# Two-layer attention on Trainium2: scores as three float32r products of split q and k

## The chip, the cores and the metric

One Trainium2 chip, 8 cores. Each core computes one image of the batch of 8, alone; nothing is exchanged between cores. The time is the device time of the slowest core in microseconds, as the median of several runs.

## The reference

Two attention layers follow each other on x of shape (8, 512, 32, 32), so 1024 pixels of 512 channels to an image, 8 heads of 64 channels.

```python
# layer 0, after a group norm of 32 groups: xn
qkv = jnp.einsum('oc,bct->bot', qkv_w, xn) + qkv_b[None, :, None]
qkv = qkv.reshape(b * n_heads, 3 * ch, t)
q, k, v = (qkv[:, :ch], qkv[:, ch:2 * ch], qkv[:, 2 * ch:])
weight = jnp.einsum('bct,bcs->bts', q * scale, k * scale)
weight = jax.nn.softmax(weight.astype(jnp.float32), axis=-1)
h = jnp.einsum('bts,bcs->bct', weight, v).reshape(b, c, t)
h = jnp.einsum('oc,bct->bot', proj_w, h) + proj_b[None, :, None]
out = (x2 + h) / np.sqrt(2.0)
# layer 1: the same without a norm and without the division, on the output of layer 0
```

## The kernel before

Everything is float32 in value. The linear projections use three float32r products: an operand is split into a high part, rounded to float32r, and a rest (`HI`, `LO`), and high x high, high x low and low x high are added up in PSUM. The scores (q times k) and the attention (probabilities times v) are float32 matmuls, which the trace shows as two instructions each.

A layer runs over four pairs of heads, and in a pair over eight blocks of 128 query pixels: 32 steps (`STEPS`), numbered through in the texts. In each step TensorE first issues the scores of the next block (`scores`, L334) and then the items that the table in `schedule` (L34) gives for the step: projections of q, k and v of a later pair by halves or quarters (`("q", 2, 0)` is q of pair 2, its first 512 pixels), the attention of one quarter (`("pv", pair, quarter)`, `attend`, L368) and the output projection (`("proj", ...)`, `project_out`, L384). So the items of table step n stand on TensorE behind scores n + 1; in the texts "step 15" is the stretch from scores 15 to scores 16.

Scores of one block and head fill two banks of PSUM, three such slots exist (`SLOTS`), and so scores n + 1 wait for the exponential of the first head of step n. All else goes through two small banks that alternate from item to item (`group_banks`, L73; `start_small`, L286): an item waits until the item two before it has been copied out and has signalled `small_free`.

The chain of one step and head: VectorE takes the row's maximum (`maxima`, L573, on L576), ScalarE the exponential with the row's sum (`exps`, L452, on L459), VectorE the reciprocal (L581), GpSimd scales (`scale_probs`, L770, on L773), VectorE transposes blocks of 32 (`turn`, L583, on L592) and SP's queue issues 16 DMAs to a quarter (`shuffle`, L262), whose landing `attend` waits for. VectorE does its work in a written order: the first maximum of a step, then the reciprocal of the second head of the step before, a transpose, additions of output projections (L602), the second maximum, and so on. ScalarE keeps a projected q or k (`keep_qk`, L462, on L467) between or behind the two exponentials of the step; GpSimd makes the rests of weights (`rest_w`, L780, on L783) and of the attention output (`rest_o`, L786) behind both scalings of a step.

q and k of two pairs lie side by side in `qs` and `ks` (`p % 2`), as float32. Before the first scores of a pair, TensorE waits until ScalarE has emptied the bank of the last q or k (`emptied`, L293).

At the start GpSimd makes the rests of two weights of v, behind VectorE's split of x, while TensorE projects q and k of pair 0. `END_A` to `END_C` (L62) are the last attentions and projections of a layer; q and k of the next layer's pair 0 follow them.

Of the kernel before, what the change touches and what calls it, by code (L numbers as in the profile page):

```python
# [33 lines left out]
def schedule(layer):  # L34
# [8 lines left out]
    for step, item in ((0, ("v", 0, 1)), (1, ("v", 0, 2)), (1, ("v", 0, 3)), (2, ("k", 1, 0)),  # L43
# [25 lines left out]
WEIGHTS = [("k", 1, 0), ("q", 1, 1), ("v", 2, 3), ("v", 3, 4), ("o", 0, 5), ("k", 2, 6), ("q", 2, 8), ("o", 1, 11),  # L69
# [3 lines left out]
def group_banks():  # L73
# [8 lines left out]
    return {key: n % 2 for n, key in enumerate(found for found in order if found[1][0] != "turn")}  # L82


def build(nc, x, w, pm, y):
# [9 lines left out]
    with ExitStack() as ctx:  # L95
# [12 lines left out]
        qs = sb("q_heads", [P, 2, T])  # L108
        ks = sb("k_heads", [P, 2, T])
# [47 lines left out]
        o_split = sem("o_split")  # L157
        act_own = sem("act_own")
# [23 lines left out]
        bank = group_banks()  # L182
        steps = [schedule(layer) for layer in range(LAYERS)]
# [19 lines left out]
        def w_tile(kind, pair, part):  # L203

            if kind == "v":
                return wv[:, part, :, pair % 2 * P:(pair % 2 + 1) * P]
            return wo[pair % 2][:, part] if kind == "o" else wt[kind][:, part]

# [74 lines left out]
        def _(pe):  # L283
            holder = {}

            def start_small(layer, key):  # L286
# [3 lines left out]
                holder[n] = (layer, key)  # L290
                return ps_m[n]

            def emptied(layer, key):  # L293

                if holder[bank[layer, key]] == (layer, key):
                    pe.wait_ge(small_free[bank[layer, key]], 1)
# [37 lines left out]
            def scores(layer, step):  # L334

                p, qb = divmod(step, NC8)
                if qb == 0:
                    for key in (("k", p, 0), ("k", p, 1), ("q", p, 0)):
                        emptied(layer, key)
                if qb == NC8 // 2:  # L340
                    emptied(layer, ("q", p, 1))
# [4 lines left out]
                for half in range(2):  # L346
                    for h in range(2):
                        rows = slice(h * D, (h + 1) * D)
                        last = nc.tensor.matmul(ps_s[(first + h) % SLOTS][:, halves[half]], qs[rows, p % 2, qb * P:(qb + 1) * P], ks[rows, p % 2, halves[half]],  # L349
                                                start=True, stop=True)  # L350
# [521 lines left out]
```

## Time and profile before

| | |
|---|---|
| median of 3 runs | 485.61 us (485.43 to 486.17) |
| profiled execution, span of the slowest core (first to last instruction) | 484.0 us |
| what the median has above this span | 1.6 us |
| spans of the other cores | 478.2 us and up |
| TensorE, VectorE, ScalarE, GpSimd busy | 93%, 76%, 52%, 44% |
| scores on TensorE (L349) | 512 instructions, 132.0 us busy |

For the profiled execution there is its span; the time around it, launch and end, is not in the trace, and the median of the runs stands for it. A step of the inner loop takes 4.7 to 8.6 us. Busy time of TensorE counts the tail of a matmul as well, so start to start is the better measure; the granted clock is given as a share of 2.4 GHz.

### The profile page before, as it was taken

What the parts mean: (1) busy time and instruction counts of PE and PEld (TensorE: products, weight loads), DVE (VectorE), ACT (ScalarE), POOL (GpSimd) and SP (SyncE); (2) the same over time, 40 slices, a digit from 0 to 9 for tenths busy, and PEclk for the clock granted to TensorE, in tenths of its full rate; (3) what the DMA queues carried; (4) which work ended last, traced back from release to release, by engine and by line L of the source; (5) the groups of instructions that cost most, each with busy time, mean ns of one, the idle gap of its engine ahead of it and who ended that gap; (6) DMA issues with size and microseconds to landing.
All of it is one profiled execution on the core that took longest, in us unless ns stands there. A gap on an engine that the chain in (4) does not pass through costs nothing. (4 is left out here: it accounts for less than half of the span.)

```text
span 484.0 us, 8495 instructions; the slowest of 8 cores (478.2 to 484.0 us)
## 1 busy us (share of the span) xinstructions
PE 449.7 (93%) x2756; PEld 293.8 (61%) x2756; DVE 368.4 (76%) x502; ACT 252.5 (52%) x437; POOL 214.4 (44%) x205
## 2 busy tenths in 40 slices
PE   0499999999999999889999999999999999988995
PEld 0377666666665665445877766666666666644584
DVE  3647776888888878888664777688888878888842
ACT  1626565555556545544642756555554655444464
POOL 1034455545545544643441545554554554345421
PEclk9999999999999999988999999999999999999899
DMA  8301789987898888889500078788888785787762
GB/s 197 109 0 20 153 166 194 219 200 166 179 206 190 189 172 203 175 197 206 132 1 2 22 179 196 177 205 197 188 199 182 172 196 129 163 187 164 177 177 101
DMA packets 30715, 76.08 MB, mean 157 GB/s; under 512 B 8656, under 2 KB 9680, under 8 KB 30672
## 3 DMA queue, kind: packets, MB, share of 16 engines
q1 hardware_dynamic: 26928, 68.73, 61.0%
q10 hardware_dynamic: 3744, 6.82, 8.1%
q8 instruction: 22, 0.36, 0.4%
q14 instruction: 21, 0.17, 0.1%
HBM read 10.51 MB, written 2.10 MB: 26 GB/s over the span
## 5 line engine op out<-in xcount | busy, mean ns | idle before, releaser
L773 POOL TENSOR_SCALAR probs<-probs,row_inv 128x1024 f32<-128x1024 f32 x120 | 134.8, 1123 | 201.5 <-POOLq L772 104.5
L576 DVE TENSOR_REDUCE neg_max<-ps_scores 128x1 f32<-128x1024 f32 x128 | 155.1, 1213 | 79.1 <-DVEq L575 78.5
L459 ACT ACTIVATE probs<-ps_scores,neg_max 128x1024 f32<-128x1024 f32 x120 | 134.2, 1118 | 132.4 <-ACTq L455 131.5
L592 DVE STREAM_TRANSPOSE probs_blocks<-probs 128x1024 f32<-128x1024 f32 x120 | 147.0, 1225 | 0.0
L349 PE MATMUL ps_scores<-k_heads,q_heads 64*128 64x512 f32 x512 | 132.0, 635 | 8.3 <-ACT probs L459 7.4
L380 PE MATMUL ps_small<-probs_t,v_pixels 128*64 128x256 f32 x1024 | 117.3, 382 | 0.8 <-PEq L289 0.8
L380 PEld LDWEIGHTS ps_small<-probs_t,v_pixels 128*64 128x64 f32 x1024 | 72.7, 137 | 36.1 <-issue 1.6
L349 PEld LDWEIGHTS ps_scores<-k_heads,q_heads 64*128 64x128 f32 x512 | 44.9, 189 | 58.8 <-issue 45.4
L395 PEld LDWEIGHTS ps_small<-o_hi,w_o 128*128 128x128 f32 x256 | 44.7, 193 | 37.8 <-issue 37.6
L395 PE MATMUL ps_small<-o_hi,w_o 128*128 128x256 f32 x256 | 62.3, 308 | 1.1 <-PEq L289 1.1
L317 PE MATMUL ps_small<-xs,w_k 128*128 128x512 f32 x192 | 49.1, 406 | 4.3 <-DVE xs L676 3.5
L602 DVE TENSOR_TENSOR acc<-ps_small,acc 128x512 f32<-128x512 f32 x64 | 42.7, 667 | 13.2 <-DVEq L600 12.7
L331 PEld LDWEIGHTS ps_small<-w_v,xs 128*128 128x128 f32 x384 | 46.8, 191 | 7.6 <-issue 7.6
L331 PE MATMUL ps_small<-w_v,xs 128*128 128x256 f32 x384 | 49.2, 285 | 0.0
L317 PE MATMUL ps_small<-xs,w_q 128*128 128x512 f32 x192 | 47.3, 395 | 0.0
L317 PEld LDWEIGHTS ps_small<-xs,w_k 128*128 128x128 f32 x192 | 36.3, 194 | 15.8 <-issue 5.1
L317 PEld LDWEIGHTS ps_small<-xs,w_q 128*128 128x128 f32 x192 | 35.2, 188 | 13.1 <-issue 6.1
L395 PE MATMUL ps_small<-o_lo,w_o 128*128 128x256 f32 x128 | 36.6, 286 | 0.0
L789 POOL TENSOR_TENSOR o_lo<-o_sum,o_hi 128x256 fp32r<-128x256 f32 x32 | 23.9, 746 | 15.2 <-POOLq L788 15.2
L395 PEld LDWEIGHTS ps_small<-o_lo,w_o 128*128 128x128 f32 x128 | 24.9, 194 | 0.2
L459 ACT ACTIVATION_READ_ACCUMULATOR probs<-ps_scores,neg_max 128x1 f32 x120 | 23.0, 192 | 0.0
L581 DVE RECIPROCAL row_inv<-row_sum 128x1 f32<-128x1 f32 x128 | 19.1, 149 | 3.0 <-ACT probs_blocks L459 2.6
(63 smaller groups left out, 225.6 us busy)
## 6 DMA issues: line engine op xcount, KB each, us to landing
probs_t<-probs_blocks SPq DMA_DIRECT2D x480, 128.0 KB, 2.7
w_stage<-w ACTq DMA_DIRECT2D x26, 256.0 KB, 5.0
acc<-x SPq DMA_DIRECT2D x8, 256.0 KB, 6.2
probs_t<-w SPq DMA_DIRECT2D x4, 256.0 KB, 10.1
y<-acc SPq DMA_DIRECT2D x4, 256.0 KB, 2.1
y<-acc SPq DMA_DIRECT2D x8, 128.0 KB, 1.9
w_stage<-w SPq DMA_DIRECT2D x2, 256.0 KB, 10.1
per_partition<-pm SPq DMA_DIRECT2D x1, 20.0 KB, 7.1
```

Of the source, the lines that this page charges most:

```text
L317: last = nc.tensor.matmul(out[:], wt[kind][:, wl, k, :], xs[:, xl, k, halves[half]], start=n == 0, stop=n == len(terms) - 1)
L331: last = nc.tensor.matmul(out[:, i * 256:(i + 1) * 256], xs[:, xl, k, pixels], wv[:, wl, k, :], start=m == 0, stop=m == len(terms) - 1)
L349: last = nc.tensor.matmul(ps_s[(first + h) % SLOTS][:, halves[half]], qs[rows, p % 2, qb * P:(qb + 1) * P], ks[rows, p % 2, halves[half]], ...
L380: last = nc.tensor.matmul(out[h * D:(h + 1) * D, 0:256], vst[:, p, c, h * D:(h + 1) * D], pt[quarter % 2][:, :, c, h, :].rearrange("p a (b ...
L395: last = nc.tensor.matmul(out[:, i * 256:(i + 1) * 256], wo[p % 2][:, wl, 2 * part + i, :], o[:, quarter % 2, :], start=n == 0, stop=n == 2)
L459: nc.scalar.activation(probs_of(layer, u), ps_s[n % SLOTS][:], ACT.Exp, bias=neg_max[:, u % 2:u % 2 + 1], accum_out=row_sum[:, u % 2:u % 2 ...
L576: nc.vector.tensor_reduce(neg_max[:, u % 2:u % 2 + 1], ps_s[(2 * layer * STEPS + u) % SLOTS][:], AX_X, ALU.max, negate=True).then_inc(max_ ...
L581: nc.vector.reciprocal(row_inv[:, u % 8:u % 8 + 1], row_sum[:, u % 2:u % 2 + 1]).then_inc(inv_ready, 1)
L592: done = nc.vector.transpose(blocks[g % 3][:, :, :, u % 2, u // 2 % 2, :].rearrange("p t c i -> p c t i"), probs_of(layer, u).rearrange("p ...
L602: add = nc.vector.tensor_tensor(at, ps_m[n][:].rearrange("p (c q) -> p c q", c=2), at, ALU.add)
L773: nc.gpsimd.tensor_scalar(probs_of(layer, u), probs_of(layer, u), row_inv[:, u % 8:u % 8 + 1], 1.0, ALU.mult, ALU.mult).then_inc(probs_rea ...
L789: nc.gpsimd.tensor_tensor(o_lo[:, quarter % 2, :], o_sum[:, quarter % 2, :], o_hi[:, quarter % 2, :].bitcast(F32), ALU.subtract).then_inc( ...
```

## The change

q and k are split like the operands of the projections: ScalarE writes the high part (float32r) and, with a second activation, the full value into `qk_sum` (two buffers, one half of 512 pixels each); GpSimd subtracts the two into the low part (`rest_qk`). The scores are then three float32r products, the two heads of a pair one after the other in each, on rows 0 to 63 and 64 to 127 as before. k is kept for two pairs, q for one only. For that the table projects halves of q at other steps (and v of pair 1 earlier). TensorE waits for GpSimd's count (`qk_split`) instead of the emptied bank. The bank of a q or k is signalled free after the second activation, and that activation waits until GpSimd has read the buffer of two before.

```diff
-                       (3, ("k", 1, 1)), (3, ("q", 1, 0)), (4, ("q", 1, 1)), (5, ("v", 1, 0)), (6, ("v", 1, 1)), (8, ("v", 1, 2)),
-                       (10, ("k", 2, 0)), (12, ("k", 2, 1)), (14, ("q", 2, 0)), (16, ("v", 1, 3)), (18, ("q", 2, 1)),
-                       (20, ("k", 3, 0)), (20, ("k", 3, 1)), (22, ("q", 3, 0)), (24, ("q", 3, 1))):
+                       (3, ("k", 1, 1)), (3, ("q", 1, 0)), (4, ("v", 1, 0)), (5, ("v", 1, 1)), (6, ("q", 1, 1)), (8, ("v", 1, 2)),
+                       (10, ("k", 2, 0)), (12, ("k", 2, 1)), (13, ("q", 2, 0)), (16, ("q", 2, 1)), (18, ("v", 1, 3)),
+                       (20, ("k", 3, 0)), (20, ("k", 3, 1)), (21, ("q", 3, 0)), (24, ("q", 3, 1))):
...
-WEIGHTS = [("k", 1, 0), ("q", 1, 1), ("v", 2, 3), ("v", 3, 4), ("o", 0, 5), ("k", 2, 6), ("q", 2, 8), ("o", 1, 11),
+WEIGHTS = [("k", 1, 0), ("q", 1, 1), ("v", 2, 2), ("v", 3, 3), ("o", 0, 5), ("k", 2, 6), ("q", 2, 8), ("o", 1, 11),
...
+def qk_places():
+    order = []
+    for layer in range(LAYERS):
+        order += [(layer, key) for key in (FIRST_K, FIRST_Q, SECOND_K, SECOND_Q)]
+        order += [(layer, key) for step in schedule(layer) for key in step if key[0] in "qk"]
+    return {key: n for n, key in enumerate(order)}
...
-        qs = sb("q_heads", [P, 2, T])
-        ks = sb("k_heads", [P, 2, T])
+        qs = sb("q_heads", [P, 2, T], F32R)
+        ks = sb("k_heads", [P, 2, 2, T], F32R)
+        qk_sum = sb("qk_sum", [P, 2, HALF])
...
+        def head_part(key, part):
+            kind, pair, half = key
+            return (qs[:, part] if kind == "q" else ks[:, part, pair % 2])[:, halves[half]]
...
                 if qb == 0:
-                    for key in (("k", p, 0), ("k", p, 1), ("q", p, 0)):
-                        emptied(layer, key)
+                    pe.wait_ge(qk_split, 1 + max(place[layer, key] for key in (("k", p, 0), ("k", p, 1), ("q", p, 0))))
                 if qb == NC8 // 2:
-                    emptied(layer, ("q", p, 1))
+                    pe.wait_ge(qk_split, 1 + place[layer, ("q", p, 1)])
...
                 for half in range(2):
-                    for h in range(2):
-                        rows = slice(h * D, (h + 1) * D)
-                        last = nc.tensor.matmul(ps_s[(first + h) % SLOTS][:, halves[half]], qs[rows, p % 2, qb * P:(qb + 1) * P], ks[rows, p % 2, halves[half]],
-                                                start=True, stop=True)
-                        if half == 1:
-                            last.then_inc(scores_ready, 1)
+                    for n, (ql, kl) in enumerate(((HI, HI), (HI, LO), (LO, HI))):
+                        for h in range(2):
+                            rows = slice(h * D, (h + 1) * D)
+                            last = nc.tensor.matmul(ps_s[(first + h) % SLOTS][:, halves[half]], qs[rows, ql, qb * P:(qb + 1) * P], ks[rows, kl, p % 2, halves[half]],
+                                                    start=n == 0, stop=n == 2)
+                            if half == 1 and n == 2:
+                                last.then_inc(scores_ready, 1)
...
-                nc.scalar.activation((qs if kind == "q" else ks)[:, pair % 2, halves[half]], ps_m[n][:], ACT.Identity, bias=bias_at(layer, pair, "qk".index(kind)),
-                                     scale=SCALE if kind == "q" else 1.0).then_inc(small_free[n], 1)
+                nc.scalar.activation(head_part(key, HI), ps_m[n][:], ACT.Identity, bias=bias_at(layer, pair, "qk".index(kind)),
+                                     scale=SCALE if kind == "q" else 1.0)
+                if at > 1:
+                    act.wait_ge(qk_split, at - 1)
+                own(nc.scalar.activation(qk_sum[:, at % 2, :], ps_m[n][:], ACT.Identity, bias=bias_at(layer, pair, "qk".index(kind)),
+                                         scale=SCALE if kind == "q" else 1.0))
+                act.sem_inc(small_free[n], 1)
+                act.sem_inc(qk_out, 1)
...
+            def rest_qk(layer, key):
+                pool.wait_ge(qk_out, 1).then_inc(qk_out, -1)
+                nc.gpsimd.tensor_tensor(head_part(key, LO), qk_sum[:, place[layer, key] % 2, :], head_part(key, HI).bitcast(F32), ALU.subtract).then_inc(qk_split, 1)
...
             for n, (kind, pair) in enumerate(FIRST_W[2:]):
                 rest_w(kind, pair, first_w(2 + n))
+            for key in (FIRST_K, FIRST_Q, SECOND_K, SECOND_Q):
+                rest_qk(0, key)
...
                     scale_probs(layer, 2 * step)
                     scale_probs(layer, 2 * step + 1)
+                    for key in before:
+                        if key[0] in "qk":
+                            rest_qk(layer, key)
...
+                    for key in (FIRST_K, FIRST_Q, SECOND_K, SECOND_Q):
+                        rest_qk(layer + 1, key)
...
-    nc = bacc.Bacc("TRN2", target_bir_lowering=False, num_devices=1)
+    nc = bacc.Bacc("TRN2", target_bir_lowering=False, num_devices=1, dynamic_dma_scratch_size=4096)
```

How the table moves the instructions shows best on TensorE around scores 14 to 16. Before, step 15 begins with its scores (L349), then come the first half of q of pair 2 (w_q) and an output projection, and then scores 16:

```order
L349 MATMUL ps_scores<-k_heads,q_heads 128x512 x4
L317 MATMUL ps_small<-xs,w_q 128x512 x12
L395 MATMUL ps_small<-o_hi,w_o 128x256
L395 MATMUL ps_small<-o_lo,w_o 128x256
L395 MATMUL ps_small<-o_hi,w_o 128x256 x2
L395 MATMUL ps_small<-o_lo,w_o 128x256
L395 MATMUL ps_small<-o_hi,w_o 128x256
L349 MATMUL ps_scores<-k_heads,q_heads 128x512 x4
```

In the change (scores are L359, projections of q and k L327, output projections L405, the attention L390) this half of q stands in step 14, ahead of that step's output projection and attention, with the scores of step 15 last:

```order
L359 MATMUL ps_scores<-k_heads,q_heads 128x512 x12
L327 MATMUL ps_small<-xs,w_q 128x512 x12
L405 MATMUL ps_small<-o_hi,w_o 128x256
L405 MATMUL ps_small<-o_lo,w_o 128x256
L405 MATMUL ps_small<-o_hi,w_o 128x256 x2
L405 MATMUL ps_small<-o_lo,w_o 128x256
L405 MATMUL ps_small<-o_hi,w_o 128x256
L390 MATMUL ps_small<-probs_t,v_pixels 64x256 x16
L359 MATMUL ps_scores<-k_heads,q_heads 128x512 x12
```

Between scores 15 and scores 16 only the five rows of an output projection are left. The same holds for q of pair 3 in steps 22 and 23.

On GpSimd, in the same place, two scalings (L791) of a step are followed by the subtraction of what was projected in it. The rows run from the scalings of step 13 to those of steps 15 and 16 (k_heads and q_heads are the low parts, w_k a weight's rest, o_lo that of the attention output):

```order
L791 TENSOR_SCALAR probs<-probs,row_inv 128x1024 x2
L812 TENSOR_TENSOR k_heads<-qk_sum,k_heads 128x512
L801 TENSOR_TENSOR w_k<-w_stage,w_k 128x512
L791 TENSOR_SCALAR probs<-probs,row_inv 128x1024 x2
L812 TENSOR_TENSOR q_heads<-qk_sum,q_heads 128x512
L807 TENSOR_TENSOR o_lo<-o_sum,o_hi 128x256
L791 TENSOR_SCALAR probs<-probs,row_inv 128x1024 x4
```

The two rows L812 are new; the others stood there before in the same order. The q_heads row stands behind both scalings of step 14, of which the second belongs to the second head.

## Rows read from the trace of the kernel before

**Rows 1.** The page's head and its first part.

```profile
span 484.0 us, 8495 instructions; the slowest of 8 cores (478.2 to 484.0 us)
...
PE 449.7 (93%) x2756; PEld 293.8 (61%) x2756; DVE 368.4 (76%) x502; ACT 252.5 (52%) x437; POOL 214.4 (44%) x205
```

**Rows 2.** The cores: span and mean granted clock of TensorE.

```profile
core 4: 484.0 us, clock 0.983
core 5: 478.2 us, clock 0.999
```

**Rows 3.** Timeline of step 15: start, length, engine, line, operation, [idle before].

```profile
124.80 1.99 PE L349 MATMUL ps_scores<-k_heads,q_heads 64*128 64x512 f32 x8
...
126.72 3.01 PE L317 MATMUL ps_small<-xs,w_q 128*128 128x512 f32 x12
...
129.57 0.28 PE L395 MATMUL ps_small<-o_hi,w_o 128*128 128x256 f32 x1
...
129.85 0.69 ACT L467 ACTIVATE q_heads<-ps_small,per_partition 128x512 f32<-128x512 f32 x1 [0.37 <-ACTq L466]
...
130.59 0.70 PE L349 MATMUL ps_scores<-k_heads,q_heads 64*128 64x512 f32 x2 [0.15 <-ACT q_heads L467]
```

**Rows 4.** Timeline of TensorE, two stretches of 0.2 us inside one scores block.

```profile
155.48 0.59 PE L349 MATMUL ps_scores<-k_heads,q_heads 64*128 64x512 f32 x2
...
155.91 0.59 PE L349 MATMUL ps_scores<-k_heads,q_heads 64*128 64x512 f32 x2
```

**Rows 5.** The same, second and last of the twelve matmuls of one q projection.

```profile
151.40 0.39 PE L317 MATMUL ps_small<-xs,w_q 128*128 128x512 f32 x1
...
153.69 0.39 PE L317 MATMUL ps_small<-xs,w_q 128*128 128x512 f32 x1
```

**Rows 6.** Timeline of weight loads: four at a block's start, and one alone.

```profile
154.94 0.30 PEld L349 LDWEIGHTS ps_scores<-k_heads,q_heads 64*128 64x128 f32 x4 [0.36 <-ACT q_heads L467]
...
202.22 0.19 PEld L395 LDWEIGHTS ps_small<-o_hi,w_o 128*128 128x128 f32 x1 [0.76 <-issue]
```

**Rows 7.** Timeline of step 27, which holds scores and an output projection only.

```profile
200.31 1.99 PE L349 MATMUL ps_scores<-k_heads,q_heads 64*128 64x512 f32 x8
...
202.44 1.23 DVE L576 TENSOR_REDUCE neg_max<-ps_scores 128x1 f32<-128x1024 f32 x1 [1.08 <-DVEq L575]
...
203.58 0.15 DVE L581 RECIPROCAL row_inv<-row_sum 128x1 f32<-128x1 f32 x1
...
203.93 1.12 POOL L773 TENSOR_SCALAR probs<-probs,row_inv 128x1024 f32<-128x1024 f32 x1 [2.39 <-POOLq L788]
...
205.01 0.72 POOL L789 TENSOR_TENSOR o_lo<-o_sum,o_hi 128x256 fp32r<-128x256 f32 x1
...
205.04 1.14 PE L349 MATMUL ps_scores<-k_heads,q_heads 64*128 64x512 f32 x2 [1.85 <-ACT probs L459]
```

**Rows 8.** Timeline of the start: GpSimd's second rest of w_v, and the first scores.

```profile
30.49 1.28 POOL L783 TENSOR_TENSOR w_v<-probs_t,w_v 128x512 fp32r<-128x512 f32 x1 [0.35 <-POOLq L782]
...
33.55 0.70 PE L349 MATMUL ps_scores<-k_heads,q_heads 64*128 64x512 f32 x2
```

**Rows 9.** Timeline between the layers: second half of k kept, first scores.

```profile
259.53 0.69 ACT L467 ACTIVATE k_heads<-ps_small,per_partition 128x512 f32<-128x512 f32 x1 [2.03 <-ACTq L466]
...
262.06 0.70 PE L349 MATMUL ps_scores<-k_heads,q_heads 64*128 64x512 f32 x2
```

**Rows 10.** Windows: length, busy by engine (PE, PEld, DVE, ACT, POOL), clock, DMA share.

```profile
193.88:200.31 6.43, 6.43 (x48) 3.67 (x47) 6.21 (x10) 3.60 (x7) 4.59 (x4) 1.00 0.88 180
205.04:213.16 8.12, 8.12 (x46) 4.09 (x46) 7.04 (x11) 2.96 (x6) 4.18 (x5) 0.79 0.99 226
...
106.37:118.37 12.00, 12.00 (x73) 7.24 (x72) 10.73 (x15) 6.72 (x12) 6.43 (x6) 1.00 0.77 161
```

**Rows 11.** Windows of core 5: the step that is second in rows 10.

```profile
204.92:211.34 6.42, 6.42 (x47) 3.66 (x47) 6.42 (x9) 2.94 (x5) 4.12 (x4) 1.00 1.02 233
```

More of the change, by code:

```diff
@@ L157, in build @@
         o_split = sem("o_split")
+        qk_out = sem("qk_out")
+        qk_split = sem("qk_split")
         act_own = sem("act_own")
@@ L182, in build @@
         bank = group_banks()
+        place = qk_places()
         steps = [schedule(layer) for layer in range(LAYERS)]
@@ L283, in _ @@
         def _(pe):
-            holder = {}
             def start_small(layer, key):
@@ L289, in start_small @@
                 pe.wait_ge(small_free[n], 1).then_inc(small_free[n], -1)
-                holder[n] = (layer, key)
                 return ps_m[n]
-            def emptied(layer, key):
-                if holder[bank[layer, key]] == (layer, key):
-                    pe.wait_ge(small_free[bank[layer, key]], 1)
             def project_qk(layer, key):
@@ L465, in keep_qk @@
                 n = bank[layer, key]
+                at = place[layer, key]
                 act.wait_ge(to_act, 1).then_inc(to_act, -1)
-                nc.scalar.activation((qs if kind == "q" else ks)[:, pair % 2, halves[half]], ps_m[n][:], ACT.Identity, bias=bias_at(layer, pair, "qk".index(kind)),
-                                     scale=SCALE if kind == "q" else 1.0).then_inc(small_free[n], 1)
+                nc.scalar.activation(head_part(key, HI), ps_m[n][:], ACT.Identity, bias=bias_at(layer, pair, "qk".index(kind)),
[6 more added lines that the diff above has]
+                act.sem_inc(qk_out, 1)
             def keep_v(layer, key):
```

## Prediction

> **What bounds the kernel now.** I read the page's first part: TensorE is busy for 93% of the span, no other engine for more than 76% [rows 1]. Next I read the cores: the fastest takes 478.2 us at a mean granted clock of 0.999, the slowest, which sets the time, 484.0 us at 0.983 [rows 2]. The timeline of TensorE in one step (scores of a block of 128 pixels, then that step's projections) shows the matmuls back to back: scores at 124.80, a projection of q at 126.72, an output projection at 129.57, the next scores at 130.59 after only 0.15 us of idle [rows 3]. So a microsecond of TensorE work saved in such a step is a microsecond off the time, as long as a step stays longer than its chain: scores, maximum, exponential, next scores.
>
> **The scores themselves.** Before, one step's scores are four float32 matmuls that run as eight instructions, two heads at once: pairs start 0.43 us apart (155.48 and 155.91, two each) [rows 4]. The block lasts 1.92 us (124.80 to 126.72) [rows 3]: four pairs make 1.72, and 0.20 goes into entering and leaving it. After, three products make twelve instructions, six pairs. One float32r matmul of 512 columns takes 0.229 us in a projection: ten from 151.40 to 153.69 [rows 5]. If a pair of heads takes what one such matmul takes, the block lasts 6 x 0.229 + 0.20 = 1.57 us: 0.35 us less, in 64 steps **-22.1 us**. I take this value since its row is the nearest, the same type and width. No row shows float32r in half of the rows, so both ends are kept. Half of the float32 pair, 0.215 us, gives 1.49 us and -27.5 us. If each pair had to wait for its weights, it would take 0.229 + 0.11 = 0.34 us (four loads in 0.30 us where one takes 0.19, so a pair of loads takes 0.11 [rows 6]), the block 2.24 us, and the change +20.5 us.
>
> The Trainium skill (TensorE: Matmul & The Clock Gate, Part 3, "The mechanism") says that a weight load runs beside matmuls in flight only when it goes to another group of rows; by that the upper end would hold, +20.5 us instead of -22.1. The trace speaks against it: ten matmuls on all rows, each with its own load, need 0.229 us apiece [rows 5], which leaves no room for a load in between.
>
> **What the moved q costs.** The low part of q now exists only after ScalarE has written two copies and GpSimd has subtracted them, and the subtraction stands behind both scalings of its step. The second of these waits for a reciprocal that VectorE does only after the first maximum of the next step. For q of pair 2, projected in the step of scores 14, the low part can therefore come only late in step 15, and scores 16 wait for it. With scores at 200.31 the trace shows this chain: maximum at 202.44, reciprocal at 203.58, scaling at 203.93, GpSimd free at 205.01 [rows 7]. With a subtraction of 1.28 us (GpSimd's for 512 columns [rows 8]) and a signal of 0.05, step 15 takes 4.70 + 1.28 + 0.05 = 6.03 us, less the 0.35 of its scores. Only an output projection of 0.87 us is left beside that, since q (2.85 us, 126.72 to 129.57) and its keep have gone to step 14: 1.57 + 0.87 leave TensorE idle for some 3.1 us.
>
> Step 14 grows by these 2.85 us, and by a new wait: q, the output projection and the attend now stand in one step, the two small banks alternate, and so the attend needs q's bank. Two activations of 0.69 from 129.85 end at 131.23, the attend could start at 130.44 (scores at 130.59 less 0.15) [rows 3]: 0.8 us. The two steps cost 2.85 + 0.8 + 6.03 - 5.79 (124.80 to 130.59) = 3.9 us on top of the scores' gain. In steps 22 and 23 (q of pair 3) ScalarE's second copy also waits for the first k's subtraction, which ends 5.62 us into the step (4.70 - 0.35 + 1.28); with 0.69 more that is 6.3, against an attend at 5.3: 1.1 us instead of 0.8, so 4.2 us. In two layers **+16.2 us**.
>
> **Start, boundary, small terms.** At the start GpSimd ends the rest of w_v at 31.77, and 0.35 us pass before its next (as before 30.49); three subtractions make 31.77 + 0.35 + 3.84 = 35.96 instead of 33.55 [rows 8]: **+2.4**. Between the layers the second k's keep starts at 259.53; two activations, a subtraction and signals of 0.2 end at 262.4 instead of 262.06 [rows 9]: **+0.35**. The 0.15 us wait of scores 20 goes, as its q is two steps earlier: -0.3. At each layer's end three steps get shorter by 0.35 while the last shuffled quarter's DMAs do not; I estimate +0.5 there, up to 2.1.
> The other subtractions, 24 of 32, have a step or more until they are needed, and GpSimd is busy 44% of the span [rows 1]. Two output-projection steps take 12.00 us and VectorE 10.73 of them [rows 10]; they would take 11.3, so VectorE still covers. v of pair 1 comes a step earlier beside equal work: nothing; should its weights come late, ScalarE waits ahead of a step with two projections, and nothing is lost until 2 us. The smaller scratch is used by nothing here.
>
> Sum so far: -22.1 + 16.2 + 2.4 + 0.35 - 0.3 + 0.5 = **-2.95 us**.
>
> **The clock.** After 1.85 us of idle before 205.04 [rows 7] core 4's granted clock falls, and the step from there takes 8.12 us at a mean of 0.79; the same kind of step at 193.88 takes 6.43 at 1.00 [rows 10]. So a fall from 2.4 to 1.2 GHz costs up to 1.7 us. Core 5 takes 6.42 at 1.00 for that step [rows 11]: the same idle did not always bring a fall, and the difference between the cores, 5.8 us [rows 2], is about that of four falls. The change makes four new idles, each nearly twice as long. I take four more falls on the slowest core at 1.25 each (part of the low clock lies inside the idle): **+5.0**.
>
> **Forecast.** -2.95 + 5.0 = +2.0 us: the profiled span of 484.0 becomes 486.0. The median of the runs shown lies 1.6 us above that span, so the predicted time is **487.6 us**, slightly slower. By itself this case reaches from 484.5 to 492.
>
> **Rivals.**
> 1. *The clock doesn't pay, or a pair is faster than I took* (faster than before). Without further falls the sum is -2.95: 482.7 us; with pairs of 0.215 us as well, 477.3. For it: core 5 kept its clock over the same idle. Against: the new idles are longer, and the slowest core counts. It decides from two or fewer more falls, or from pairs under some 0.224 us. Chance 0.34.
> 2. *VectorE or the DMAs become the bound.* The DMA share is already 0.77 to 0.99 [rows 10], and VectorE's cover shrinks from 1.27 to 0.57 us in two steps. Half of the gain lost in 48 steps is +8.4 us: 496 us. Against: no attend inside a layer now waits for its quarter visibly. Chance 0.10.
> 3. *The rest of q is not waited for*, because idle of steps 15 and 23 is less than I worked out. Without the 16.2 us and the new falls: 485.6 - 19.1 = 466.5 us. Against: the order on GpSimd shows no earlier place. Chance 0.06.
> 4. *The change doesn't do what it says*: pairs don't overlap, or wait for their weights (0.34 us a pair): 487.6 + 42.6 = 530 us. Against: rows 4 to 6 show both overlaps, each alone. Chance 0.04.
>
> **How the numbers follow.** The forecast has 0.46. Changes under 0.2%, 1 us, can't be told from none. Rival 1 lies almost wholly below 484.6, rival 3 wholly, and a little of the forecast: faster 0.39. Rivals 2 and 4 and most of the forecast lie above 486.6: slower 0.48. Between them 0.13. The range takes in the forecast and rival 1 down to pairs of 0.215 us, and rival 2 up to 497; left out are rivals 3 and 4 and some of 2's upper half. Since cases of both signs hold most of the chance, it is wide: 477 to 497.
>
> **What would show it.** Right: scores blocks of 1.57 us in dense steps with twelve instructions; TensorE idle some 3 us ahead of scores 16 and 24 of each layer, ended by GpSimd's subtraction; the attends of steps 14 and 22 late by about 1 us; the first scores near 36 us; a granted clock of 0.5 behind several of these idles. Wrong: blocks above 1.92 us (rival 4), waits of attends for DMAs or of scores for exponentials in every step (rival 2), or scores 16 that start right behind the output projection (rival 3). With everything right but clocks near 0.99 on the slowest core, rival 1 holds.

## The result and the profile after

The changed kernel takes **490.47 us** (median of 5 runs) beside 485.61 us for the kernel before on the same chip: a ratio of 1.0101, 95% interval 1.0079 to 1.0122. It is 1.0% slower; 487.6 us with a range of 477 to 497 was predicted. In some executions, one of these five among them (549.41 us), the cores of one die show a lower clock and take longer; the ratios and intervals leave such executions out.

The page's head and busy line, and the slowest core (compare [rows 1, 2]):

```profile
span 488.1 us, 9207 instructions; the slowest of 8 cores (485.0 to 488.1 us)
...
PE 433.0 (89%) x3012; PEld 324.8 (67%) x3012; DVE 368.0 (75%) x502; ACT 271.0 (56%) x469; POOL 254.8 (52%) x237
```

```profile
core 0: 488.1 us, clock 0.976
```

TensorE is busy for 16.7 us less than before, and yet the span is 4.1 us longer. So the time must lie in idle TensorE, and the page's groups (busy and mean ns, then the idle time before them and what ended most of it) name two places:

```profile
L359 PE MATMUL ps_scores<-k_heads,q_heads 64*128 64x512 f32 x768 | 111.0, 423 | 22.8 <-POOL q_heads L812 12.6
L390 PE MATMUL ps_small<-probs_t,v_pixels 128*64 128x256 f32 x1024 | 118.7, 386 | 6.6 <-PEq L305 6.6
```

12.6 us of idle ahead of scores are ended by GpSimd's subtraction of q: four times 3.14. The attends (L390) wait 6.6 us for their bank or their landing. The second number to read is the clock: by the cores' rows the slowest core misses 488.1 x 0.024 = 11.7 us of full speed, where it was 484.0 x 0.017 = 8.2 us before [rows 2].

The timeline from scores 14 to scores 16 of core 0 shows how this idle comes about (start, length, engine, line, operation, [idle before]):

```profile
118.21 1.66 PE L359 MATMUL ps_scores<-k_heads,q_heads 64*128 64x512 f32 x12
...
119.80 3.01 PE L327 MATMUL ps_small<-xs,w_q 128*128 128x512 f32 x12
...
123.53 0.68 ACT L483 ACTIVATE qk_sum<-ps_small,per_partition 128x512 f32<-128x512 f32 x1
...
124.46 3.67 PE L390 MATMUL ps_small<-probs_t,v_pixels 128*64 128x256 f32 x32 [0.94 <-PEq L305]
...
128.07 1.66 PE L359 MATMUL ps_scores<-k_heads,q_heads 64*128 64x512 f32 x12
...
131.01 0.15 DVE L599 RECIPROCAL row_inv<-row_sum 128x1 f32<-128x1 f32 x1
...
131.37 1.12 POOL L791 TENSOR_SCALAR probs<-probs,row_inv 128x1024 f32<-128x1024 f32 x1 [4.56 <-POOLq L811]
...
132.45 1.26 POOL L812 TENSOR_TENSOR q_heads<-qk_sum,q_heads 128x512 fp32r<-128x512 f32 x1
...
133.77 2.93 PE L359 MATMUL ps_scores<-k_heads,q_heads 64*128 64x512 f32 x12 [3.14 <-POOL q_heads L812]
```

Read it from the end. Scores 16 start at 133.77 after 3.14 us of idle. They were released by the subtraction at 132.45, which stood behind the scaling at 131.37, which waited for the reciprocal at 131.01. The q that it subtracts was in SBUF at 124.21, the end of the copy that starts at 123.53: eight microseconds before the subtraction starts. The block at 118.21 lasts 1.59 us, until the projection at 119.80 (1.92 before [rows 3]), and the attend at 124.46 comes 0.94 us late, right behind the end of q's second copy at 124.21, which frees the bank. Behind the idle the block takes 2.93 us: the clock is low.

The windows of core 0 give the steps (length, busy by engine, granted clock, DMA share, GB/s); the first four are steps 14, 15, a stretch across 15 and 16, and 16; then 22, 23, 24; then step 26 and step 9:

```profile
118.21:128.07 9.86, 8.92 (x64) 6.72 (x63) 7.30 (x10) 6.56 (x11) 5.86 (x5) 1.00 0.77 172
...
128.07:133.77 5.70, 2.56 (x21) 1.81 (x19) 3.90 (x5) 2.04 (x4) 2.40 (x3) 0.94 0.70 154
133.14:139.97 6.83, 6.20 (x27) 4.20 (x29) 5.21 (x8) 2.41 (x4) 3.48 (x4) 0.50 1.01 226
133.77:142.66 8.89, 8.89 (x51) 5.75 (x52) 6.80 (x10) 3.61 (x6) 3.97 (x4) 0.65 0.75 169
...
173.43:183.71 10.28, 8.92 (x64) 6.72 (x64) 5.46 (x7) 5.89 (x11) 5.96 (x5) 1.00 0.51 130
183.71:189.41 5.70, 2.56 (x20) 1.82 (x19) 3.90 (x5) 2.04 (x4) 2.40 (x3) 1.00 0.69 165
189.41:195.50 6.09, 6.09 (x51) 4.02 (x51) 5.74 (x10) 2.44 (x5) 2.85 (x3) 1.00 0.95 212
...
200.73:206.83 6.10, 6.10 (x51) 4.05 (x50) 6.10 (x10) 4.08 (x7) 4.98 (x5) 1.00 0.90 216
...
89.88:95.53 5.65, 5.59 (x44) 4.75 (x43) 5.36 (x8) 3.66 (x7) 3.48 (x4) 1.00 1.00 213
```

Step 26 took 6.43 us before [rows 10] and takes 6.10: 0.33 us less, which is the products' gain. Steps 16 and 24 hold the same TensorE work behind the same idle. One takes 8.89 us at 0.65, the other 6.09 at 1.00: a fall of the clock costs 2.8 us here, and the idle alone does not decide whether it comes. On the other seven cores of this execution three or four of the four new idles are followed by a fall, 25 of 32 on all eight, most of them at about 1.5 us. Step 9 was meant to gain 0.33 us too, but took 5.69 before and takes 5.65:

```profile
88.70:94.39 5.69, 5.69 (x41) 4.33 (x39) 4.62 (x6) 3.74 (x7) 3.19 (x4) 1.00 1.01 228
```

(this row is a window of the kernel before). Last, the timeline of the start, of the first layer's end and of the second's, which answers to [rows 8, 9]:

```profile
34.91 1.26 POOL L812 TENSOR_TENSOR k_heads<-qk_sum,k_heads 128x512 fp32r<-128x512 f32 x1
36.23 1.82 PE L359 MATMUL ps_scores<-k_heads,q_heads 64*128 64x512 f32 x12 [2.30 <-POOL k_heads L812]
...
232.82 3.67 PE L390 MATMUL ps_small<-probs_t,v_pixels 128*64 128x256 f32 x32 [0.76 <-PEq L305]
...
263.62 0.69 ACT L478 ACTIVATE k_heads<-ps_small,per_partition 128x512 fp32r<-128x512 f32 x1 [1.45 <-ACTq L477]
...
266.58 0.72 PE L359 MATMUL ps_scores<-k_heads,q_heads 64*128 64x512 f32 x4 [0.36 <-POOL k_heads L812]
...
461.20 3.67 PE L390 MATMUL ps_small<-probs_t,v_pixels 128*64 128x256 f32 x32 [0.42 <-PEq L305]
```

### The profile page after: what moved, and what is told of

Its sections match the earlier page's. It is cut to its first block and busy times, and to the rows that moved or that the text cites. A ratio compares the mean times of both kernels' runs of the same rounds, so it can differ in the third digit from the quotient of the medians.

```text
span 488.1 us, 9207 instructions; the slowest of 8 cores (485.0 to 488.1 us)
## 1 busy us (share of the span) xinstructions
PE 433.0 (89%) x3012; PEld 324.8 (67%) x3012; DVE 368.0 (75%) x502; ACT 271.0 (56%) x469; POOL 254.8 (52%) x237
## 5 line engine op out<-in xcount | busy, mean ns | idle before, releaser
L791 POOL TENSOR_SCALAR probs<-probs,row_inv 128x1024 f32<-128x1024 f32 x120 | 135.0, 1125 | 162.7 <-POOLq L790 60.2
L359 PE MATMUL ps_scores<-k_heads,q_heads 64*128 64x512 f32 x768 | 111.0, 423 | 22.8 <-POOL q_heads L812 12.6
L390 PE MATMUL ps_small<-probs_t,v_pixels 128*64 128x256 f32 x1024 | 118.7, 386 | 6.6 <-PEq L305 6.6
L359 PEld LDWEIGHTS ps_scores<-k_heads,q_heads 64*128 64x128 f32 x768 | 70.5, 192 | 53.7 <-issue 18.4
L390 PEld LDWEIGHTS ps_small<-probs_t,v_pixels 128*64 128x64 f32 x1024 | 76.0, 138 | 40.5 <-issue 9.8
L405 PE MATMUL ps_small<-o_hi,w_o 128*128 128x256 f32 x256 | 63.0, 310 | 1.2 <-PEq L305 1.2
L405 PEld LDWEIGHTS ps_small<-o_hi,w_o 128*128 128x128 f32 x256 | 45.2, 196 | 19.4 <-issue 19.1
L327 PE MATMUL ps_small<-xs,w_k 128*128 128x512 f32 x192 | 49.0, 406 | 4.3 <-DVE xs L694 3.5
L341 PEld LDWEIGHTS ps_small<-w_v,xs 128*128 128x128 f32 x384 | 48.1, 196 | 4.2 <-issue 4.2
L341 PE MATMUL ps_small<-w_v,xs 128*128 128x256 f32 x384 | 50.7, 290 | 0.1
L327 PE MATMUL ps_small<-xs,w_q 128*128 128x512 f32 x192 | 47.3, 395 | 0.0
L327 PEld LDWEIGHTS ps_small<-xs,w_k 128*128 128x128 f32 x192 | 36.3, 194 | 14.2 <-DVE xs L694 3.6
L327 PEld LDWEIGHTS ps_small<-xs,w_q 128*128 128x128 f32 x192 | 35.2, 188 | 9.9 <-issue 2.9
L405 PE MATMUL ps_small<-o_lo,w_o 128*128 128x256 f32 x128 | 36.9, 288 | 0.0
L502 ACT ACTIVATE o_hi<-ps_small,per_partition 128x256 fp32r<-128x256 f32 x32 | 15.0, 470 | 23.0 <-ACTq L500 23.0
L405 PEld LDWEIGHTS ps_small<-o_lo,w_o 128*128 128x128 f32 x128 | 25.3, 198 | 0.2
L483 ACT ACTIVATE qk_sum<-ps_small,per_partition 128x512 f32<-128x512 f32 x32 | 21.8, 682 | 2.3 <-POOL k_heads L812 2.3
```

The costliest lines, as they stand in the source:

```text
L327: last = nc.tensor.matmul(out[:], wt[kind][:, wl, k, :], xs[:, xl, k, halves[half]], start=n == 0, stop=n == len(terms) - 1)
L341: last = nc.tensor.matmul(out[:, i * 256:(i + 1) * 256], xs[:, xl, k, pixels], wv[:, wl, k, :], start=m == 0, stop=m == len(terms) - 1)
L390: last = nc.tensor.matmul(out[h * D:(h + 1) * D, 0:256], vst[:, p, c, h * D:(h + 1) * D], pt[quarter % 2][:, :, c, h, :].rearrange("p a (b ...
L405: last = nc.tensor.matmul(out[:, i * 256:(i + 1) * 256], wo[p % 2][:, wl, 2 * part + i, :], o[:, quarter % 2, :], start=n == 0, stop=n == 2)
L483: own(nc.scalar.activation(qk_sum[:, at % 2, :], ps_m[n][:], ACT.Identity, bias=bias_at(layer, pair, "qk".index(kind)), scale=SCALE if kin ...
L791: nc.gpsimd.tensor_scalar(probs_of(layer, u), probs_of(layer, u), row_inv[:, u % 8:u % 8 + 1], 1.0, ALU.mult, ALU.mult).then_inc(probs_rea ...
```

## The experiments

Theory: the products pay some 20 us, and the late low part of q, the bank that q holds, the start and the clock behind the new idles take more than that away. Rivals: the products pay less than that because VectorE or the DMAs take over; the clock, not the waits, is the loss; or the waits have another cause than the order on GpSimd. Ratios below are to the kernel before on the same chip; the runs stand on more than one chip, where that kernel takes 485.6 or 486.6 us, so a difference of a microsecond between two runs is better read from the ratios.

### Each half of the change alone

**Products alone.** The kernel before with its old table; `qs` and `ks` become float32r, and the block becomes three products.

```diff
+                    for n in range(3):
+                        for h in range(2):
...
-                            last = nc.tensor.matmul(..., start=True, stop=True)
+                            last = nc.tensor.matmul(..., start=n == 0, stop=n == 2)
```

> The kernel before with only the scores changed: three float32r products, all three of the high parts (so the scores come out about threefold; no low parts, no second copy, no subtraction), q and k of two pairs kept and the old table. Theory (the products save 0.33 us in each of 64 steps, and the moved q and its rest take it back): blocks of 1.58 us, about 21 us off, 463 to 467 us. Rival (VectorE or the DMAs become the bound once the scores are shorter): 471 us or more, with waits for exponentials or landings in ordinary steps.

Measured: 465.84 us, ratio 0.9593 (0.9555 to 0.9631), so 19.8 us less. In the windows of its core 0, step 26 reads

```profile
185.60:191.70 6.10, 6.10 (x51) 4.03 (x50) 6.10 (x10) 3.60 (x7) 4.63 (x4) 1.00 0.82 127
```

TensorE has no idle in it, and it is as short as in the change, but VectorE has none either (6.10 of 6.10 us). Rival 2 of the prediction is out, but only just: the next saving on TensorE in such a step would find VectorE full.

One step gives most of its gain away already here, with the old table and without any moved q. Step 9 takes 5.57 us (window of core 0), against 5.69 before:

```profile
85.68:91.25 5.57, 5.57 (x44) 4.74 (x42) 5.19 (x8) 3.68 (x7) 3.39 (x4) 1.00 1.05 249
```

The timelines of this run and of the kernel before show ScalarE's second copy of the attention of step 8, which frees its small bank, and the projection of v that needs this bank:

```profile
87.50 0.46 ACT L486 ACTIVATE o_sum<-ps_small,per_partition 128x256 f32<-128x256 f32 x1
88.22 3.10 PE L331 MATMUL ps_small<-w_v,xs 128*128 128x256 f32 x24
```

```profile
90.13 0.47 ACT L485 ACTIVATE o_sum<-ps_small,per_partition 128x256 f32<-128x256 f32 x1
91.42 3.03 PE L331 MATMUL ps_small<-w_v,xs 128*128 128x256 f32 x24
```

Before, the bank was free at 90.60, 0.8 us ahead of the projection. Here it is free at 87.96 and the projection starts 0.26 us later, about as late as the attend behind q's copy in the change. ScalarE makes this copy behind the second exponential of step 8, whose maximum comes late, as VectorE is busy for 5.82 of that step's 6.09 us. So this wait follows from the shorter scores; that reading rests on the timelines, no run takes the wait away.

**Moves alone.** The change with one float32 product of the high parts for the scores; the low parts are made and waited for.

```diff
-                    for n, (ql, kl) in enumerate(((HI, HI), (HI, LO), (LO, HI))):
...
+                                                ks[rows, HI, p % 2, halves[half]].bitcast(F32), start=True, stop=True)
```

> The change with the scores as one float32 product of the high parts (low parts made and waited for, but not used). Theory: all that the moves, the rests and the clock cost stays, the gain of the products goes: 21 us above the change, 509 to 514 us, steps 15 and 23 at 6.0 us. Rival (the costs of the change come from the products crowding VectorE, GpSimd or the DMAs): less than 505 us, as the crowding goes with them.

Measured: 515.49 us, ratio 1.0627 (1.0602 to 1.0653), 1.5 us above the expected range. Steps 14, 15 and 24 of the slowest core (windows):

```profile
121.49:131.68 10.19, 9.24 (x59) 6.35 (x58) 7.36 (x10) 6.61 (x11) 5.86 (x5) 1.00 0.72 161
131.68:137.71 6.03, 2.90 (x17) 1.47 (x15) 3.90 (x5) 2.04 (x4) 2.40 (x3) 1.00 0.67 145
...
194.74:203.78 9.04, 9.04 (x46) 4.78 (x47) 6.57 (x10) 3.26 (x5) 3.54 (x4) 0.69 0.66 151
```

Steps 14 and 15 are the change's plus 0.33 us each (10.19 and 6.03 against 9.86 and 5.70), so in these steps the two halves add up. Step 9 takes 5.70 us here, 5.69 before: the moves cost it nothing. Step 24 shows what a fall costs with float32 scores, 9.04 - 6.43 = 2.6 us. The totals do not add up: -19.8 and +29.9 make +10.1, while the change cost 4.9. This kernel's slowest core has a mean clock of 0.961, so it misses 513.5 x 0.039 = 20.0 us of full speed, 11.8 more than the kernel before; that of the products alone misses 463.3 x 0.011 = 5.1, 3.1 less than before. Together that is +8.7, where the change misses 3.5 more. The 5.2 us between them are as many as the totals are over, so the clock can account for them, though how much of it falls on busy TensorE was not separated.

### The late low part and the clock

**Subtraction between the scalings.** GpSimd subtracts the first q or k of a step ahead of the second head's scaling.

```diff
                     scale_probs(layer, 2 * step)
+                    for key in inputs[:1]:
+                        if key[0] in "qk":
+                            rest_qk(layer, key)
                     scale_probs(layer, 2 * step + 1)
-                    for key in before:
+                    for key in inputs[1:]:
```

> GpSimd subtracts the first q or k of a step between the two scalings instead of behind both; nothing else differs from the change. Theory (scores 16 and 24 wait for the subtraction of q, which stands behind a scaling that needs the next step's first maximum): steps 15 and 23 fall from 5.70 us to the 4.4 to 4.5 us of their exponential's chain, 5 us in all, and the idle on TensorE from 3.14 to about 1.9 us, so that fewer clock falls follow: 481 to 485 us. Rival (VectorE, the DMAs or the exponentials hold these steps anyway): steps 15 and 23 stay above 5.3 us and the time at 489 us or more.

Measured: 483.77 us, ratio 0.9964 (0.9944 to 0.9983). Steps 14, 15, 16 and 22 (windows), and scores 16 in the timeline:

```profile
116.29:126.17 9.88, 8.92 (x64) 6.71 (x64) 7.26 (x10) 6.57 (x11) 7.12 (x6) 1.00 0.79 188
126.17:130.69 4.52, 2.58 (x21) 1.87 (x19) 2.71 (x4) 2.05 (x4) 1.21 (x2) 1.00 0.59 156
130.69:138.31 7.62, 7.62 (x52) 5.33 (x52) 7.58 (x11) 3.08 (x5) 3.37 (x4) 0.78 0.92 212
169.07:178.95 9.88, 8.92 (x64) 6.72 (x64) 5.45 (x7) 5.79 (x11) 7.21 (x6) 1.00 0.54 133
```

```profile
130.69 0.83 PE L359 MATMUL ps_scores<-k_heads,q_heads 64*128 64x512 f32 x3 [1.95 <-ACT probs L469]
```

Step 15 falls from 5.70 to 4.52 us, and what ends the idle is now the exponential. The order on GpSimd is therefore the cause of this wait for the subtraction; 1.95 us of idle stay, since the step holds less TensorE work than its chain takes. Step 22 falls from 10.28 to 9.88, as ScalarE's second copy no longer waits for the other subtraction. The idles are shorter, and the fall behind this one costs 7.62 - 6.10 = 1.5 us, not 2.8. The edit has a price too: step 25 takes 5.82 us instead of 5.23, with VectorE busy for 5.80 of them.

**Idle filled.** The output projection of steps 15 and 23 is issued four times; each round starts anew in the same bank.

```diff
-                for i in range(2):
+                for i in range(2) if (quarter, part) != (3, 1) or p > 1 else (0, 1) * 4:
```

> The change, with the output projection of steps 15 and 23 issued four times over (the last one counts), so that TensorE works for 2.2 of the 3.14 us in which it waits. Theory (part of the loss is the granted clock behind these idles): steps 15 and 23 keep their 5.70 us, step 16 falls from 8.9 to 6.1 us, the mean clock of the cores rises from about 0.977 to 0.985 or more, and the time falls by 2 to 6 us to 484.5 to 488.5. Rival (the falls cost nothing, since the waits behind them have slack): 490 us as before this edit, within 1.

Measured: 485.79 us, ratio 1.0010 (0.9978 to 1.0042). Steps 15 and 16 of the slowest core (windows):

```profile
128.33:134.05 5.72, 4.73 (x39) 3.99 (x37) 3.28 (x5) 2.04 (x4) 2.42 (x3) 1.00 0.62 162
134.05:140.14 6.09, 6.09 (x51) 4.02 (x51) 6.09 (x8) 2.41 (x4) 2.88 (x3) 1.00 0.97 220
```

Work that is of no use made the kernel 4.7 us faster (4.4 by the ratios, whose intervals lie apart). Step 15 is as long as in the change, 5.72 us, but the step behind it takes 6.09 us at 1.00 instead of 8.89 at 0.65. So the clock's share of the loss is measured with the waits left as long as they were; the slowest core's mean clock is 0.996 there. Not all of it comes from steps 16 and 24: on this core step 28 takes 6.09 us in both layers, where the change's slowest core takes 7.62 behind an idle of the same 1.94 us that this edit does not touch.

### The bank that q holds, and the start

**q behind the attend.** In steps 14 and 22, TensorE projects q last, and ScalarE keeps things in that order.

```diff
+                at = [n for n, item in enumerate(items[step]) if item in (("q", 2, 0), ("q", 3, 0))]
+                items[step].insert(at[0] if at else len(items[step]), ("pv", p, quarter))
```

> The change, with q of pairs 2 and 3 projected behind the attend of steps 14 and 22 instead of ahead of it, and ScalarE keeping what it takes in that order. My theory says that the attends of these steps stall (0.94 and 1.36 us on the changed kernel's slowest core, twice each) because they need the bank that q fills and that is free only after two activations: with q behind, the stalls go, 2 x 2.3 = 4.6 us, and steps 14 and 22 take some 8.9 us instead of 9.86 and 10.27. The low part is made in step 15 and 23 as before, behind both scalings, so those steps stay at 5.70 us with 3.1 us of idle and their falls of the clock. About 486 us instead of 490.5. The rival, that the order of the items only moves the stall (q or the next output projection then waits for the attend's bank, or the later low part makes scores 16 and 24 later still), says 489 us or more.

Measured: 488.74 us, ratio 1.0063 (1.0041 to 1.0084): 1.7 us less than the change (1.8 by the ratios, whose intervals overlap), where 4.6 were expected. Steps 14 to 16 of its slowest core (windows), and that core:

```profile
116.64:125.69 9.05, 9.05 (x65) 6.21 (x64) 7.25 (x10) 6.03 (x11) 5.87 (x5) 1.00 0.99 235
125.69:131.39 5.70, 2.56 (x20) 1.82 (x20) 3.90 (x5) 2.48 (x4) 2.40 (x3) 0.91 0.89 137
131.39:140.08 8.69, 8.69 (x51) 5.64 (x52) 6.80 (x10) 3.62 (x6) 3.98 (x4) 0.67 0.70 168
```

```profile
core 6: 486.9 us, clock 0.970
```

Step 14 has no idle any more: 9.05 us, so the bank was the cause of the stall, and the rival's new stall did not come (step 15 is 5.70 us as before). Steps 14 and 22 take 9.05 us in both layers, 4.0 us less in all than in the change. Three things keep the time from following. The slowest core has a mean clock of 0.970 and misses 486.9 x 0.030 = 14.6 us of full speed, 2.9 more than the change's 11.7; but some of the low clock lies in idle, and by the lengths of the steps the falls cost 11.1 us here against 10.0 there. From the last scores to the end this core takes 31.2 us against 29.9, which the edit does not explain. And the other cores gained more (479.9 to 485.5 us, where the change's took 485.0 to 487.8), but the slowest sets the time. The expectation held the clock and the ends fixed.

**Both edits together.**

> The two edits together: GpSimd subtracts the first q or k of a step between the two scalings (which alone gave 483.8 us), and q of pairs 2 and 3 is projected behind the attend. If the two losses, the late low part and the bank's stall, are independent, the stalls of 0.94 us left in steps 14 and 22 go as well, 2 x 1.9 = 3.8 us: about 480 us, steps 15 and 23 near 4.5 us. If they are one loss seen twice, as q now comes later in its step and its low part with it, steps 15 and 23 grow again by what the stalls give: 483 to 485 us.

Measured: 482.45 us, ratio 0.9926 (0.9900 to 0.9952). Steps 14 and 15 (windows) show that the two waits are independent, 9.04 and 4.51 us, so steps 14 and 22 gave 4 x 0.83 = 3.3 of the expected 3.8 us. Most of what is above 480 us goes with the clock, 0.972 on the slowest core against 0.981 with the subtraction alone: seven steps behind falls instead of five, at 1.5 us each.

```profile
118.38:127.42 9.04, 9.04 (x63) 6.20 (x62) 7.25 (x10) 6.03 (x11) 5.86 (x5) 1.00 0.87 202
127.42:131.93 4.51, 2.57 (x19) 1.85 (x19) 2.70 (x4) 2.47 (x4) 2.47 (x3) 1.00 0.88 219
```

**GpSimd's order at the start.**

```diff
-            for n, (kind, pair) in enumerate(FIRST_W[2:]):
-                rest_w(kind, pair, first_w(2 + n))
-            for key in (FIRST_K, FIRST_Q, SECOND_K, SECOND_Q):
-                rest_qk(0, key)
+            rest_qk(0, FIRST_K)
+            rest_qk(0, FIRST_Q)
+            rest_w(*FIRST_W[2], first_w(2))
+            rest_qk(0, SECOND_K)
+            rest_w(*FIRST_W[3], first_w(3))
+            rest_qk(0, SECOND_Q)
```

> The change, with GpSimd's order at the start changed alone: the low parts of the first k and q ahead of the two rests of w_v, the second k's between those. My theory says that the first scores wait for three subtractions in a row behind the rests of w_v. With the new order they wait for the second k's keep and one subtraction: first scores at about 34.2 us instead of 36.23, the idle of TensorE ahead of them 0.3 to 0.6 us instead of 2.3, and the low clock of the first step, which follows that idle, gone or shorter. 2.0 us less, up to 3.5 with the clock: 487 to 488.5 us. The rival, that the projection of v behind the first scores then waits for its rests for as long, says 490 us and an idle of 2 us ahead of that projection.

Measured: 489.68 us, ratio 1.0067 (1.0041 to 1.0093). The median is above the expected range; the ratio times 485.61 us, 488.9, is 1.6 us less than the change, but the two intervals overlap. The timeline of the slowest core bears the mechanism out: the idle ahead of the first scores is 0.64 us instead of 2.30, no idle stands ahead of the projection of v behind them, and the first step takes 4.66 us instead of 6.13, as the fall behind the long idle is gone.

```profile
34.76 1.66 PE L359 MATMUL ps_scores<-k_heads,q_heads 64*128 64x512 f32 x12 [0.64 <-POOL k_heads L812]
36.39 3.11 PE L341 MATMUL ps_small<-w_v,xs 128*128 128x256 f32 x24
```

**All three, and the idle put to use.** The first output projection of steps 14 and 22 moves one step later, into the idle.

```diff
-                if step + 2 + part < STEPS - 1:
+                at = step + 2 + part + (quarter == 3 and part == 0 and p < 2)
...
-                    behind_q = bool(projections) and before[0][0] == "q"
+                    behind_q = bool(projections) and before[0][0] == "q" or len(projections) > 1
```

> The three edits together (subtraction between the scalings, q behind the attend, low parts of the first k and q first at the start), and the first output projection of steps 14 and 22 moved one step later, beside the other one, into the idle of steps 15 and 23; VectorE adds the two behind the second maximum there. From 480 us for the first two: 2 us less by the start, and 4 x 0.87 = 3.5 us less by the moved output projections, since steps 15 and 23 hold 1.58 + 1.74 = 3.3 us of TensorE work against a chain of 4.5 us and so do not grow: about 474.5 us, with idle of 1.1 us instead of 1.9 in them. If VectorE, which now adds twice in one of these steps, makes the next maximum late, the moved projections give nothing: 478 us. Products alone without any of q's moves took 465.8 us, the bound for this.

Measured: **476.93 us**, ratio 0.9806 (0.9784 to 0.9828), faster than both kernels. Steps 14, 15, 16 and 25 of the slowest core (windows), and the late attend at the first layer's end on core 0 (timeline):

```profile
115.19:123.37 8.18, 8.18 (x57) 5.43 (x56) 6.66 (x9) 6.03 (x11) 5.85 (x5) 1.00 0.93 216
123.37:127.89 4.52, 3.29 (x26) 2.58 (x26) 2.71 (x4) 2.48 (x4) 2.50 (x3) 1.00 0.92 184
127.89:134.01 6.12, 6.12 (x51) 4.15 (x52) 6.12 (x10) 2.41 (x4) 2.85 (x3) 1.00 0.93 223
183.86:190.26 6.40, 5.49 (x32) 4.00 (x31) 6.40 (x11) 3.67 (x7) 3.79 (x4) 1.00 0.42 97
```

```profile
225.24 5.21 PE L392 MATMUL ps_small<-probs_t,v_pixels 128*64 128x256 f32 x32 [3.74 <-PEq L307]
```

The moved output projection costs nothing in step 15 (4.52 us) and step 16 keeps its clock. Two waits take back part. In step 25 VectorE is busy for all 6.40 us, and TensorE idles for 0.91 until ScalarE has copied the attention out of the bank that the next q needs, as in step 9 above; with q behind the attend and the subtraction between the scalings alone this step took 5.25. And on five of the eight cores an attend at the first layer's end is late: from the last scores of the first layer to the first of the second they take 40.6 to 41.7 us, the other three 36.7 to 38.2. So VectorE, the engine of rival 2, does hold up one step. On the slowest core these two waits are 2 x 1.15 and 3.3 us (40.61 against 37.32 with the two edits), more than the 2.4 us above the expected 474.5; the expectation held the clock fixed, and the mean clock of the slowest core rose from 0.972 to 0.988. What makes that attend late was not taken apart.

## Why the prediction came out as it did

The time came out on the side that was forecast and inside that case's own range of 484.5 to 492; the forecast of 487.6 was 2.9 us too low. Of these, 2.1 lie in the span (488.1 instead of 486.0), and 0.8 in what the median has above it (2.4 instead of 1.6). By its terms, on core 0 of the change and core 4 of the kernel before:

| term | predicted, us | measured, us | from |
|---|---|---|---|
| products, 64 blocks | -22.1 | -21.1 | step 26, 6.43 to 6.10 |
| moved q | +16.2 | +16.8 | steps 14, 15, 22, 23 |
| start | +2.4 | +2.7 | first scores 36.23, 33.55 before [rows 8] |
| between the layers and at their ends | +0.85 | +1.6 | see below |
| wait of scores 20 | -0.3 | -0.2 | step 19, 5.80 to 5.37, of which 0.33 is the products' |
| step 9's gain not had, twice | 0 | +0.6 | 5.65 us, 5.69 before, 0.33 not gained |
| clock | +5.0 | +3.5 | 11.7 and 8.2 us missing; the same by steps, see below |

- **Products.** Right in mechanism: the block is 1.59 us against 1.57. The Trainium skill (TensorE: Matmul & The Clock Gate, Part 3, "The mechanism") lets a weight load run beside matmuls in flight for another group of rows or into a background weight buffer, and in its list of what overlaps names the first alone. The trace agrees with the wider reading: matmuls on all rows, each with its own load, start 0.229 us apart [rows 5], and a wait for each load would have made the block 2.24 us by the prediction's bound. What did not hold is that every one of the 64 blocks gives its full gain, see step 9 below.
- **Moved q.** Step 15 was forecast at 5.68 us with some 3.1 of idle (its own terms leave 3.24) and took 5.70 with 3.14; subtracting between the scalings took the wait for the subtraction away. The stall of the attend was forecast at 0.8 us and took 0.94; in step 22 it was forecast at 1.1 and took 1.36. For the term, steps 14 and 15 take 15.56 us against 12.22 (118.37 to 130.59 [rows 3, 10]), plus 0.66 for the gain of two blocks: 4.0 us; steps 22 and 23 with 15.98, beside the same 12.22, 4.4; in two layers 16.8.
- **Start and ends.** For the start the mechanism is shown by the reordered start. From the second k's keep to the first scores of the second layer it is 2.96 us against 2.53 [rows 9], +0.43; the attend at 232.82 waits 0.76, and the one at 461.20, at the second layer's end, 0.42. The estimate of 0.5 for both ends held these 1.2 us only in its upper bound. They are true of these two cores only: before, the attend at the first layer's end waits not at all on core 4 but up to 1.77 us on others, and in the change 0.42 to 1.74.
- **Step 9** is where a step of the prediction failed. It counted the gain of the products in all 64 steps, since TensorE runs without a gap. Step 9 gained 0.04 us of 0.33, in both layers. Moving v of pair 1, which was put at nothing, is not the cause: the moves alone leave step 9 at 5.70 us, and the products alone, with the old table, gain only 0.12 there. The small bank of the attention, freed by ScalarE's second copy, comes too late for the shorter step. The moves add less than 0.1 us to that.
- **The clock** has the right sign and the wrong form. The prediction took four more falls at 1.25 us. Of the four idles of 3.14 us on core 0 only two, ahead of step 16 of each layer, brought a fall, but there the clock was 0.50 for 6.83 us, and the steps lost 2.8 and 2.7. The idle at the start brought a third, 1.5 us. Against them, the falls that core 4 had in step 30 of both layers did not come on core 0 (8.01 and 7.96 us before, 6.11 and 6.10 now), 3.1 us, and those in step 28 were 0.3 cheaper in all. That makes +3.6, near the +3.5 of the mean clocks; that it lies near 5.0 is partly luck. Filling the idle ahead of steps 16 and 24 gave 4.7 us back, so rival 1 (the clock doesn't pay) is refuted: without that loss the change could not be told from the kernel before (ratio 1.0010).
- **Rival 3** (the low part is not waited for) and **rival 4** (pairs don't overlap) fall by the 3.14 us and the 1.59 us.

The measured terms add up to +3.9 us beside a span that is 4.1 longer.

## What to carry to other kernels

When a step gets a new producer on another engine, follow the order on that engine: here a subtraction of 1.3 us behind one scaling stood at the end of four idles of 3.14 us, and a place one scaling earlier took 1.2 us off each. The rest of the idle stayed, as the moved q left the step with less TensorE work than its chain of 4.5 us. Look at the granted clock behind every idle that you make, and do not count a stall that you remove at its full length: 4.0 us off the steps gave 1.7, and part of the rest was the clock. Work that can be moved into the idle pays twice, once by its own time and once by the clock.

## What was unexpected of the hardware

The granted clock of core 0 stood at 0.50 for 6.83 us (133.14 to 139.97) after 3.14 us of idle, although TensorE was busy for 6.20 of them; behind the next idle of that length on the same core it did not fall at all (5.70 us at 1.00, then 6.09 at 1.00). And where only idle was taken out of steps 14 and 22, as with q behind the attend, the mean clock of the slowest core was lower: 0.967 to 0.975 in its executions, where the change's have 0.972 to 0.976. Why was not settled.
